# Expert tiles contracted two slots behind in the tail, routing in two halves, combining over four slots

## The diff under test

- For tiles 31 and later (slots 65 on), TensorE contracts a tile two slots behind its own instead of one, and ScalarE instead of VectorE copies the result out of PSUM.
- Routing of a batch, before in two slots of VectorE (`choose`, `rows_of`), is in more pieces: `choose` (top two) at the end of one slot, `chosen` (masks) at the head of the next, `places` at the end of a slot, `rows_of` at the head of the slot after. The steps ahead of it in the last batch are moved by a slot too. The last batch's send is at slot 73 instead of 71.
- Combining is spread over slots: first half, second half, statistics, and the final step two slots later (slots 60, 61, 62, 64 for the first batch, where it was 57, 58, 59; 76 to 80 for the second, where it was 79 to 81; 89 to 93 for the third, where it was 88 to 90).
- The second batch is gathered in four pairs of indirect DMAs, in slots 66, 69, 71 and 72, instead of eight DMAs in slot 73.

```diff
-FETCH = (51, 73, 81, 96)
-COMBINE = (57, 79, 88, 97)
+FETCH = ((51, 51, 51, 51), (66, 69, 71, 72), (82, 82, 82, 82), (96, 96, 96, 96))
+COMBINE = (60, 76, 89, 97)
+FINISH = (64, 80, 93, 99)
...
 BESIDE = {"oT3": 2, "norm3": 3, "aT": 3, "proj": 4, "z": 5, "x1": 6, "mid": 6, "v": 7, "vT": 8, "y": 8,
-          "logits": 8, "choose": 9, "rank": 10, "rows": 10, "weights": 11, "load": 13}
-ALONE = {"oT3": 1, "norm3": 1, "aT": 2, "proj": 2, "z": 3, "x1": 3, "mid": 4, "v": 4, "vT": 5, "y": 5,
-         "logits": 5, "choose": 6, "rank": 6, "rows": 7, "weights": 8, "load": 8}
-
-AHEAD_BESIDE, AHEAD_ALONE = {"vT", "rank"}, {"aT", "vT"}
+          "logits": 9, "choose": 9, "rank": 10, "rows": 10, "send": 11, "weights": 12, "load": 14}
+ALONE = {"oT3": 1, "norm3": 1, "aT": 2, "proj": 2, "z": 3, "x1": 4, "mid": 4, "v": 5, "vT": 6, "y": 6,
+         "logits": 7, "choose": 7, "rank": 8, "rows": 8, "send": 9, "weights": 10, "load": 10}
+
+AHEAD_BESIDE, AHEAD_ALONE = {"vT", "logits", "rank"}, {"aT", "vT"}
...
+def contracted_at(g):
+
+
+    for n in range(B * TILES):
+        b, i = divmod(n, TILES)
+        if START[b] + i + (2 if n >= TURNS else 1) == g:
+            return b, i
+    return None
...
-            def gate(g, n, e):
+            def gate(n, e):
                 if before_in_turn(n):
                     pe.wait_ge(s_hid, before_in_turn(n))
-                if not turn_of(n) and begun(g):
-                    pe.wait_ge(s_evac, min(begun(g), TURNS))
+                if not turn_of(n) and n:
+                    pe.wait_ge(s_evac, min(n, TURNS))
                 expand(n, 1, e)
 
             def contract(n, e):
                 pe.wait_ge(s_hid, n + 1)
                 if n >= TURNS + 2:
-                    pe.wait_ge(s_evac, n - 1)
+                    pe.wait_ge(s_evac_act, n - 1 - TURNS)
...
-                now, then = tile_at(g), tile_at(g - 1)
+                now, then = tile_at(g), contracted_at(g)
...
+            def evacuate(b, i):
+                n = b * TILES + i
+                act.wait_ge(s_dn, n + 1)
+                if n == TURNS or i == 0:
+                    act.wait_ge(s_stored, 16 * STORES * b)
+                act.activation(o_tiles[:, i, :], o_place(n), ACT.Copy).then_inc(s_evac_act, 1)
...
                 if now is not None:
                     tanh(*now)
+                then = contracted_at(g)
+                if then is not None and then[0] * TILES + then[1] >= TURNS:
+                    evacuate(*then)
...
                 elif b is not None:
-                    combine(b, 0, finish_groups(b)[0])
+                    combine_first(b, range(T))
                 b = batch_in(COMBINE, g - 1)
                 if b is not None and b < B - 1:
-                    combined_stats(b, 0, finish_groups(b)[0])
+                    combine_second(b, range(T))
                 b = batch_in(COMBINE, g - 2)
                 if b is not None and b < B - 1:
-                    finish(b, 0, finish_groups(b)[0])
+                    combined_stats(b, 0, range(T))
+                b = batch_in(FINISH, g)
+                if b is not None and b < B - 1:
+                    finish(b, 0, range(T))
...
             for g in range(SLOTS):
-                now, then = tile_at(g), tile_at(g - 1)
+                now, then, done = tile_at(g), tile_at(g - 1), contracted_at(g)
                 if then is not None:
                     hidden(*then)
                 first_of_slot(g)
-                if then is not None:
-                    evacuate(*then)
+                if done is not None and done[0] * TILES + done[1] < TURNS:
+                    evacuate(*done)
                 if now is not None:
                     hidden_act(*now)
                 last_of_slot(g)
```

More of the change, by code:

```diff
@@ L341, in layers @@
         s_ysT = [sem(f"ysT{c}_in") for c in range(len(PIECES))]
-        s_up, s_gate, s_tanh, s_act, s_hid, s_dn, s_evac = (
-            sem(n) for n in ("up_done", "gate_done", "tanh_done", "act_done", "hid_done", "down_done", "evacuated"))
+        s_up, s_gate, s_tanh, s_act, s_hid, s_dn, s_evac, s_evac_act = (
+            sem(n) for n in ("up_done", "gate_done", "tanh_done", "act_done", "hid_done", "down_done",
+                             "evacuated_dve", "evacuated_act"))
         s_stored, s_comb = sem("o_rows_stored"), sem("combined")
@@ L359, in o_place, with wait_evacuated @@
             return scores_ps[:, 2 + n % 2, 0:C] if n >= TURNS else ug_ps[:, 1, W:W + C]
+        def wait_evacuated(eng, n):
+            eng.wait_ge(s_evac, min(n, TURNS))
+            if n > TURNS:
+                eng.wait_ge(s_evac_act, n - TURNS)
         def wait_full(eng, name, b):
@@ L426, in rows_out @@
             def rows_out(b, j):
-                sp.wait_ge(s_evac, TILES * b + min(4 * j + 4, TILES))
+                wait_evacuated(sp, TILES * b + min(4 * j + 4, TILES))
                 if j == 0 and b >= 2:
@@ L450, in _ @@
                     rows_out(done[0], done[1] // 4)
-                b = batch_in(COMBINE, g - 2)
+                b = batch_in(FINISH, g)
                 if b is not None:
@@ L533, in send, with fetch @@
                             y_split[:, t, :, :].rearrange("p s c -> p (s c)"), None).then_inc(s_sent, 16)
[L535 to L545, removed]
+            def fetch(b, t):
+                if t == 0:
+                    pool.wait_ge(s_stored, 16 * STORES * (b + 1))
+                    if b == 0:
+                        pool.wait_ge(s_split, SPLITS)
+                    else:
+                        pool.wait_ge(s_comb, FINISHED[b])
+                for k in range(K):
+                    pool.indirect_dma_start(
+                        fetched[:, k, t, :], None, o_rows[b % 2],
+                        bass.IndirectOffsetOnAxis(row_no[:, b, t, k:k + 1], 0)).then_inc(s_fetched[t], 16)
             def y_parts(b):
@@ L596, in _ @@
                 p, s, att, post, prep = stage(g)
-                b = batch_in(COMBINE, g - 1)
+                b = batch_in(COMBINE, g - 2)
                 if b is not None:
@@ L625, in _ @@
                     prep_rstd(p + 2)
-                b = batch_at("rows", g)
+                b = batch_at("send", g)
                 if b is not None:
@@ L629, in _ @@
                     normed(b)
-                b = batch_in(FETCH, g)
-                if b is not None:
-                    fetch(b)
+                for b in range(B):
+                    for t in range(T):
+                        if FETCH[b][t] == g:
+                            fetch(b, t)
         @block.tensor
@@ L826, in _ @@
                 if now is not None:
-                    gate(g, now[0] * TILES + now[1], expert[now])
+                    gate(now[0] * TILES + now[1], expert[now])
         @block.scalar
@@ L1142, in choose, with chosen @@
                 st.wait()
+            def chosen(b):
                 st.do(v.tensor_copy(top_no[:, :, :], top_at[:, :, 0:K]))
@@ L1150, in choose, with places @@
                 v.tensor_tensor(mask[:, :, :], hot[:, :, 0, :], hot[:, :, 1, :], ALU.add).then_inc(s_mask, 1)
-            def rows_of(b):
+            def places(b):
                 wait_full(dve, "rank", b)
@@ L1169, in rows_of @@
                                        op0=ALU.mult, op1=ALU.add).then_inc(s_free[PLACE["rank", b][0]], 1)
+            def rows_of(b):
                 wait_free(dve, "rank", b)
@@ L1220, in evacuate, with combine_first @@
                 v.tensor_copy(o_tiles[:, i, :], o_place(b * TILES + i)).then_inc(s_evac, 1)
-            def combine(b, n, ts):
+            def combine_first(b, ts):
                 dve.wait_ge(s_xin, b + 1)
@@ L1228, in combine, with combine_second @@
                                                  op0=ALU.mult, op1=ALU.add))
+            def combine_second(b, ts):
                 st.wait()
@@ L1292, in first_of_slot @@
                 b = batch_at("x1", g)
-                if b is not None and b < B - 1:
+                if b is not None:
                     post_x1(b)
-                b = batch_at("mid", g)
-                if b == B - 1:
-                    post_mid(b)
                 b = batch_at("v", g)
-                if b is not None and b < B - 1:
+                if b is not None:
                     post_v(b)
@@ L1303, in first_of_slot @@
                     post_y(b)
-                b = batch_at("choose", g)
+                b = batch_at("choose", g - 1)
                 if b is not None:
-                    choose(b)
-                b = batch_at("rows", g)
+                    chosen(b)
+                b = batch_at("send", g)
                 if b is not None:
@@ L1332, in last_of_slot @@
                     o_norm(b, 3)
-                b = batch_at("x1", g)
-                if b == B - 1:
-                    post_x1(b)
                 b = batch_at("mid", g)
-                if b is not None and b < B - 1:
+                if b is not None:
                     post_mid(b)
-                b = batch_at("v", g)
```

(11 more changed lines are left out.)

## What the kernel has to compute

```python
def ffn(x, gate_w, rms_w, W1, W2, W3):          # E, K = 8, 2; DM, DE = 128, 352
    y = rmsnorm(x, rms_w)
    logits = einsum('bsd,ed->bse', y, gate_w)
    vals, idx = top_k(logits, K)
    w = softmax(vals)
    w_full = einsum('bsk,bske->bse', w, one_hot(idx, E))
    up = einsum('bsd,end->bsen', y, W1)
    gate = einsum('bsd,end->bsen', y, W2)
    out = einsum('bsen,emn->bsem', silu(up) * gate, W3)
    return x + einsum('bsem,bse->bsm', out, w_full)

x = x + layernorm(attention(layernorm(x)))
x = x + layernorm(ffn(layernorm(x)))
```

## Baseline

| | before |
|---|---|
| median of 3 runs | 377.0 us (376.48 to 381.57) |
| profiled execution: its time, span | 379.34 us, 377.4 us |
| PE busy (matmul) | 289.9 us, 77% |
| DVE busy | 221.2 us, 59% |
| ACT busy | 191.9 us, 51% |
| POOL busy | 136.9 us, 36% |

### Profiler output for the unedited kernel

One profiled execution on the slowest core, in us unless ns is written; L12 is line 12 of the kernel. 1 busy time (PEld: TensorE's weight loads), 2 busy tenths in 40 slices (PEclk: granted clock), 3 DMA queues, 4 the chain that ended last, 5 costly groups with the idle time before them and its releaser, 6 DMA issues. The chain is left out here.

```text
span 377.4 us, 7784 instructions
## 1 busy us (share of the span) xinstructions
PE 289.9 (77%) x2514; PEld 176.5 (47%) x2514; DVE 221.2 (59%) x710; ACT 191.9 (51%) x201; POOL 136.9 (36%) x148
## 2 busy tenths in 40 slices
PE   7058787686988999799999969986879869978400
PEld 5042212132224656455565535565767658667300
DVE  7957796738859484534347674446475465464333
ACT  4149899899798786376776736722111111111000
POOL 5150274147661443550352117201338727001181
PEclk9769989999699999899999989999589986975855
DMA  7950003200614016133111002710101903012020
GB/s 233 364 133 0 2 0 73 41 2 1 135 56 85 2 30 112 57 76 88 36 43 30 18 11 78 134 30 0 30 16 56 201 26 95 18 30 57 22 55 28
DMA packets 48771, 23.63 MB, mean 63 GB/s; under 512 B 30176, under 2 KB 47456, under 8 KB 48480
## 3 DMA queue, kind: packets, MB, share of 16 engines
q1 hardware_dynamic: 46688, 18.95, 21.3%
q0 software_dynamic: 2048, 4.20, 4.0%
HBM read 8.00 MB, written 8.06 MB: 43 GB/s over the span
## 5 line engine op out<-in xcount | busy, mean ns | idle before, releaser
L872 ACT ACTIVATE probs<-scores,shift 128x2048 f32<-128x2048 f32 x64 | 126.0, 1968 | 23.0 <-PE scores L713 21.4
L736 PE MATMUL up_gate<-room,w_hi 128*128 128x128 f16 x540 | 66.9, 233 | 10.6 <-DVE o_tiles L1220 9.0
L725 PE MATMUL o_acc<-probs,v_ext 128*32 128x512 f32 x512 | 72.5, 640 | 0.9 <-ACT oT L879 0.9
L736 PEld LDWEIGHTS up_gate<-room,w_hi 128*128 x540 | 41.9, 111 | 50.8 <-issue 46.2
L736 PE MATMUL up_gate<-room,w_lo 128*128 128x128 f16 (+1 forms) x270 | 57.6, 229 | 0.0
L886 ACT ACTIVATE th<-up_gate 128x384 f32<-128x384 f32 x45 | 22.0, 489 | 63.4 <-PE up_gate L736 61.2
L543 POOL DMA_INDIRECT room<-o_rows,row_no x32 | 30.7, 960 | 43.6 <-DMA o_rows<-o_tiles 34.7
L769 PE MATMUL scores<-w_sb,hid 128*128 x174 | 33.6, 341 | 11.6 <-DVE hid L1211 11.3
L1211 DVE TENSOR_TENSOR hid<-act,up_gate 128x384 f32<-128x384 f32 x45 | 24.9, 554 | 29.8 <-DVE act L1202 17.3
L713 PE MATMUL scores<-qkT 32*128 32x512 f16 x256 | 26.1, 398 | 19.4 <-ACT probs L872 17.6
L531 POOL DMA_INDIRECT y_rows<-y_split,row_no x32 | 31.4, 981 | 26.0 <-DVE row_no L1176 17.3
(11 more groups left out here) (208 smaller groups left out, 420.1 us busy)
## 6 DMA issues: line engine op xcount, KB each, us to landing
o_rows<-o_tiles SPq DMA_DIRECT2D x12, 256.0 KB, 2.9
room<-in_w1T SPq DMA_DIRECT2D x1, 1408.0 KB, 6.8
room<-in_w2T SPq DMA_DIRECT2D x1, 1408.0 KB, 9.8
w_sb<-in_w3T SPq DMA_DIRECT2D x2, 512.0 KB, 12.0
y_rows<-o_tiles SPq DMA_DIRECT2D x1, 960.0 KB, 5.1
stream<-in_x SPq DMA_DIRECT2D x1, 768.0 KB, 6.0
o_rows<-o_tiles SPq DMA_DIRECT2D x4, 192.0 KB, 2.1
out_dram<-squares SPq DMA_DIRECT2D x3, 256.0 KB, 2.3
```

The source lines that it names most:

```text
L725: ins = pe.matmul(o_ps[32 * j:32 * j + 32, 0, :], v_ext[:, b % 2, m * H + 4 * g + j, :], probs[:, u % 2, j, :], start=m == 0, stop=m == T - 1,
L736: ins = pe.matmul(dst[0:rows, c * P:(c + 1) * P], w[:, which, at], ysT[:, b % 2, y, i * P:(i + 1) * P], start=c == 0 and s == 0, stop=s == ...
L872: act.activation(probs[:, u % 2, :, :], scores_ps[:, :, :], ACT.Exp, bias=shift[:, :]).then_inc(s_exp, 1)
```

## On the chip

Faster: a run takes 5.0% less time than it did.

| | before | after |
|---|---|---|
| median | 377.4 us (376.48 to 381.57, 4 runs) | 359.88 us (356.7 to 360.0, 4 runs) |
| ratio | | 0.9495 (95% interval 0.9407 to 0.9583) |
| span of the profiled execution | 377.4 us | 358.2 us |
| mean granted clock of TensorE | 0.886 | 0.934 |
| PE busy | 289.9 us | 278.9 us |

What follows compares the result with a forecast made beforehand. TensorE was taken to bound the tile slots, except where VectorE's routing or combining delayed hid (11.3 us behind 250 us) and the clock fell. Terms summed to 20.6 us saved: 356.4, say 356.5 us, 8 in 10 between 348 and 366.

Steps and rivals of the forecast that it cites:

- The combines of the second and third batch: Second batch, 301.54 to 320.38 us: five slots fall from 18.84 to 14.0 us, saving 4.8; as much for the third.
- The last batch's routing: Six slots, 253.04 to 281.05 us: 28.0 us now, 20.8 needed at 2.8 each plus some 4; 6 of 7.2 counted.
- Everything ahead of slot 65: Two terms: 4 us from the first combine beside the third batch's routing, perhaps 1 from the second batch's routing.
- the first combine beside the third batch's routing: Four slots, 209.17 to 230.92 us: 21.75 us where the next four take 15.2; with 2 us extra matmuls, 4 saved.
- the second batch's routing: Routing of the second batch: gives perhaps 1 us.
- The feared ways back: Last send two slots later, rows may come late (slower side: contractions at 1.65 us, about 386 us); ScalarE's copy behind each tanh.
- The end: Store, eight gathers and last combine stay untouched; the last drain costs no more.

## Afterwards

### Why the prediction was right in size, and which of its terms were not

The change took the kernel from 377.4 to 359.88 us, ratio 0.9495 (0.9407 to 0.9583). The prediction was 356.5 us, in a range of 348 to 366.

**The main cause.** Before, TensorE waited 11.3 us for VectorE's hid in the tail (from 250 us on), because VectorE had a routing or combining step ahead of it in the same slot, and the granted clock fell after the waits: 0.57 between 310 and 320 us, where a contraction took 1.65 us instead of 0.92. The clock's mean there is between the two levels, 1.2 and 2.4 GHz; after the change it is 1.00 from 300 to 320 us. Contracting two slots behind removes the wait: one of 0.6 us is left. The tail, from the contraction in slot 65 to the last, took 103.8 us before and 83.6 after. With the distance and ScalarE's copies put alone into the kernel before, it took 88.0 us, 15.8 of the 20.3 us, and the kernel 362.94 us against 379.61 (ratio 0.9582). With the spreading of VectorE's work alone the tail took 101.8 us, 2.0 less than before, and the kernel 372.69 us. With both, but with the copies back on VectorE, the tail was 84.1 us against 83.6: it is the distance, not the copies (beside the spreading, as the distance with neither was not run). The gathers in pairs are not it either, as the kernel with the distance alone did without them. The 2.0 us say too little of the spreading, for in that kernel the second batch's combine ran beside two products of GpSimd, and four slots took 17.7 us that are 11.2 at 2.8 each. Without that, by an estimate from these numbers, spreading alone would be worth some 8.5 us of the tail, about half of what the distance is; no run shows it.

**The combines of the second and third batch** (predicted 9.6 us). From the contraction in slot 73 to the last, 69.2 us became 58.6, so 10.6 were won. The five slots in which the second combine stood before went, for the same tiles, from 18.84 to 14.2 us, 4.6 where 4.8 was foreseen. Right in size. The prediction credited spreading as well, since no slot of VectorE would hold a whole combine any more. Beside the distance it was not needed: with the distance alone this stretch took 57.7 us, at 2.6 to 3.0 us a slot, with the combine unspread. A combine of 2.3 us beside 1.1 us of act and hid is more than one slot of 2.75 us, but less than the slots that it may lean on when the deadline is a slot later. By itself it helped in part: the third batch's combine, five slots of 19.5 us in sum before, took 16.8 with the spreading alone.

**The last batch's routing** (predicted 6 us). Measured 9.7, from 34.7 to 25.0 us between the contractions in slots 65 and 73, which hold all of that batch's projection, logits and ranking in both kernels. The term was too small. The prediction had held back 1.2 of its own 7.2 us; it counted slots 66 to 72 alone, while 65 and 72 had 1.0 us more than ordinary slots, too; and 2.8 us a slot with 4 us of extra matmuls is 1.4 us more than these eight slots now take, of which 0.9 is a contraction that two slots of distance move out of the stretch into the next. Here the two parts both count: the distance alone gave 4.4 (that contraction included), the spreading alone 3.8, and both together more than the sum.

**Everything ahead of slot 65** (predicted 5 us: 4 for the first combine beside the third batch's routing, 1 for the second batch's routing). Measured 2.4 from the ninth Exp to slot 65. Both terms were there: the four slots that the 4 us were for went from 21.75 to 17.3 us, 4.4 less, and what lies ahead of them gave 1.3. The step that failed is one without a term: the prediction took the first combine's new place as free, and it cost 3.5 us, the next four slots taking 18.65 us instead of 15.2. The send moved one slot later and the combine three, and so the second half of the combine met GpSimd's two products of 1.05 us, which follow the eight DMAs of the send. VectorE's four operations took 3.54 us instead of 1.14, TensorE waited 1.8 us and ran its next weighted sums at the low clock. With those two products moved behind the first batch's statistics and nothing else changed, the four took 1.14 us again, and the four slots 15.2. The Trainium skill states this case in "SBUF — State Buffer", section "Who interferes with whom": a VectorE instruction with two SBUF inputs contends with a GpSimd instruction that reads SBUF, and the shared port pair is an exclusive lock. By that rule the trace agrees: both inputs of these operations are in SBUF, and the extra 2.4 us are about the 2.1 us of GpSimd's two products.

**The start** (no term). The ninth Exp came 3.4 us later than before, with the same instructions: the first transposes of x, for one, took 1.06 us instead of 0.60. The three experiments built from the changed kernel had their ninth Exp at 46.7 to 47.4 us, so it does not belong to the change's work. The changed kernel's own runs, three of 359.87 to 360.0 and one of 356.7 us, differ by just this much, and so do those of the kernel with the products moved, three of 353.02 to 353.34 and one of 356.6 us. That the start is what sets them apart is not shown, as one run of each kernel has a trace. The start and the collision, 2.8 and 3.5 us, are most of the 6.9 us between the measured span of 358.2 us and the 351.3 us of the kernel with the products moved.

**The feared ways back** did not come: the last batch's rows, sent two slots later, held up no slot (between 250 and 358 us TensorE waits for no DMA and for no copy of ScalarE in its list of waits; the short waits without a known releaser grew from 1.5 to 3.4 us in sum). The end was untouched, as foreseen: 23.8 us behind the last contraction in both kernels.

### What to carry to other kernels

When an engine's side work is in bursts, give its consumer a slot more of distance before cutting the work to fit single slots: here the distance alone was worth 15.8 us of the tail, the cutting alone 2.0 as measured, with a collision in it, and some 8.5 by estimate without. Cutting pays beside the distance where the work is a chain that crosses engines within one slot, as the routing did: it took 30.3 us with the distance alone and 25.0 with both. When steps are moved, look at what GpSimd does at their new time: VectorE operations with two SBUF inputs should not fall on a GpSimd elementwise operation.

### What the runs showed of the hardware that was not expected

- Four VectorE operations on 128x128 f32 with two SBUF inputs took 1.14 us alone and 3.54 us beside two GpSimd products of 1.06 and 1.04 us; GpSimd's own durations did not change (1.05 and 1.04 apart from VectorE). All of the delay fell on VectorE: of the four, two took 0.34 and 0.35 us, the third 1.91 although it had begun 0.7 us ahead of the first product, and the fourth 1.18. Where the overlap was smaller, the four took 2.44 us (spreading alone, first combine) and 1.68 us (changed kernel, second combine).
- The same first instructions took longer in the profiled execution of the changed kernel; the ninth Exp of attention before and after:

```profile
46.82 1.97 ACT L872 ACTIVATE probs<-scores,shift 128x2048 f32<-128x2048 f32 x1 [0.50 <-PE scores L713]
```

```profile
50.21 1.97 ACT L892 ACTIVATE probs<-scores,shift 128x2048 f32<-128x2048 f32 x1 [0.50 <-PE scores L733]
```

  TensorE's first matmuls were the longer ones (transposes of x 1.06 against 0.60 us), and the granted clock was 0.61 against 0.75 from 20 to 30 us, and 0.83 against 1.00 from 30 to 40 us. The Trainium skill says in "TensorE: Matmul & The Clock Gate" that the number of slow matmuls at a kernel's start is run-variable; these two traces agree, though what made three of the changed kernel's four runs alike is open. Differences of a few microseconds between kernels should be read from a common point behind the start.
